# A decoder layer on eight cores: VectorE's order in the feed-forward loop

### What is the reference?

```python
x = x + attention(layernorm(x), ...)
x = x + cross_attention(layernorm(x), ctx_1024, ...)
# feed-forward, on xt = layernorm(x)
Wg, Wu, Wd = (dequant_nvfp4(packed, scales) for each of gate, up, down)
gate = einsum('th,nh->tn', xt, Wg)
up = einsum('th,nh->tn', xt, Wu)
gelu = tanh(0.7978845608028654 * (gate + 0.044715 * gate ** 3)) * gate * 0.5 + gate * 0.5
inter = gelu * up
x = x + einsum('tn,hn->th', inter, Wd)
```

### What was edited?

VectorE's instructions in the loop stay the same ones, in another order. At chunk 0 the gated product comes ahead of `weights(2, 1)`, and `weights(1, 2)` goes behind `g_lo`. In every chunk the low part of the gate weights goes from between the gated product and `g_lo` to behind `g_lo`, and the scaling of the next chunk's down weights, which stood at the end of the chunk before, takes its place.

```diff
             lo_of_ffn(1, 0)
             weights(2, 0)
             lo_of_ffn(1, 1)
-            weights(2, 1)
 
             for f in range(NF):
                 dve.wait_ge(s_gelu, f + 1)
                 dve.wait_ge(s_up, f + 1)
                 dve.tensor_tensor(gated[:, f % 2, :], gated[:, f % 2, :], bank[2 + f % 2][:, :], ALU.mult).then_inc(s_gated, 1)
                 if f == 0:
+                    weights(2, 1)
+                elif f + 1 < NF:
+                    weights(f + 1, 2)
+                dve.wait_ge(s_ghi, f + 1)
+                dve.tensor_tensor(g_lo[:, f % 2, :], gated[:, f % 2, :], g_hi[:, f % 2, :].bitcast(F32),
+                                  ALU.subtract).then_inc(s_glo, 1)
+                if f == 0:
                     weights(1, 2)
                 if f + 2 < NF:
                     lo_of_ffn(f + 2, 0)
-                dve.wait_ge(s_ghi, f + 1)
-                dve.tensor_tensor(g_lo[:, f % 2, :], gated[:, f % 2, :], g_hi[:, f % 2, :].bitcast(F32),
-                                  ALU.subtract).then_inc(s_glo, 1)
-                if f + 2 < NF:
                     lo_of_ffn(f + 2, 1)
                 if f + 3 < NF:
                     weights(f + 3, 0)
                     weights(f + 3, 1)
                 if f + 1 < NF:
                     lo_of_ffn(f + 1, 2)
-                if f + 2 < NF:
-                    weights(f + 2, 2)
                 if 0 < f <= STEPS * len(LATE_DECODED):
                     decoding_step(LATE_DECODED[(f - 1) // STEPS], (f - 1) % STEPS)
```

### What does the profiler show before the change?

One profiled execution on the slowest core, in us unless ns is written; L12 is line 12 of the kernel. 1 busy time (PEld: TensorE's weight loads), 2 busy tenths in 40 slices (PEclk: granted clock), 3 DMA queues, 4 the chain that ended last, 5 costly groups with the idle time before them and its releaser, 6 DMA issues.

```text
span 360.8 us, 6024 instructions; the slowest of 8 cores (359.3 to 360.8 us)
## 1 busy us (share of the span) xinstructions
PE 353.1 (98%) x2162; PEld 310.6 (86%) x2162; DVE 313.5 (87%) x627; ACT 197.7 (55%) x348; POOL 85.4 (24%) x58
## 2 busy tenths in 40 slices
PE   8999999999999999999999999899999999999996
PEld 8878788888888888887776889799999999999995
DVE  4999999889998878887798588999999999999963
ACT  2457565766557565574785635555544444445530
POOL 0054355532455313440675302000000000000000
PEclk9999999999999999999999999999999999999999
DMA  6997644346334263212101000001000111000001
GB/s 171 296 282 115 194 119 118 80 99 140 109 104 129 76 198 110 89 36 76 51 22 37 3 2 29 31 29 31 29 31 30 38 42 40 29 31 0 2 0 58
DMA packets 13853, 28.04 MB, mean 78 GB/s; under 512 B 1664, under 2 KB 4480, under 8 KB 13824
## 3 DMA queue, kind: packets, MB, share of 16 engines
q1 hardware_dynamic: 13824, 27.66, 27.5%
HBM read 27.13 MB, written 0.52 MB: 77 GB/s over the span
## 4 chain that ended last, share of the span: by engine, by line
PE 86%; DVE 6%; DMA 3%; issue 2%; SPq 1%; ACT 1%; DVEq 0%
PE bank L443 23%; PE bank L444 22%; PE bank L445 22%; PE bank L528 3%; DMA x_others<-x_in 3%; PE bank L575 2%; PE bank L704 2%; PE bank L556 2%; PE bank L557 2%; PE bank L559 2%; DVE w_f L1159 1%; PE bank L591 1%; PE bank L580 1%; PE bank L570 1%; PE bank L571 1%
## 5 line engine op out<-in xcount | busy, mean ns | idle before, releaser
L444 PE MATMUL bank<-xT,w_hi 128*128 128x256 f32 x252 | 70.9, 281 | 0.0
L445 PE MATMUL bank<-xT,w_lo 128*128 128x256 f32 x252 | 70.8, 281 | 0.0
L443 PE MATMUL bank<-xT,w_hi 128*128 128x256 f32 x252 | 70.8, 281 | 0.0
L770 ACT ACTIVATE w_hi<-w_f 128x1024 fp32r<-128x1024 f32 x48 | 50.5, 1056 | 30.0 <-DVE w_f L1159 29.0
L397 POOL TENSOR_TENSOR wh_lo<-wqk_raw,wh_hi 128x1024 fp32r<-128x1024 f32 x15 | 36.0, 2403 | 109.0 <-ACT wh_hi L770 90.7
L1165 DVE TENSOR_TENSOR w_lo<-w_f,w_hi 128x1024 fp32r<-128x1024 f32 x45 | 54.8, 1219 | 0.5 <-ACT w_hi L770 0.5
L443 PEld LDWEIGHTS bank<-xT,w_hi 128*128 128x128 f32 x252 | 47.6, 189 | 0.5
L444 PEld LDWEIGHTS bank<-xT,w_hi 128*128 128x128 f32 x252 | 47.4, 188 | 0.5
L445 PEld LDWEIGHTS bank<-xT,w_lo 128*128 128x128 f32 x252 | 47.7, 189 | 0.0
L443 PE MATMUL bank<-xT,wh_hi 128*128 128x256 f32 (+1 forms) x132 | 44.1, 334 | 0.4 <-DVE wh_lo L1044 0.2
L445 PE MATMUL bank<-xT,wh_lo 128*128 128x256 f32 (+1 forms) x132 | 44.1, 334 | 0.0
(11 more groups left out here) (152 smaller groups left out, 818.3 us busy)
## 6 DMA issues: line engine op xcount, KB each, us to landing
wqk_raw<-wqk_in SPq DMA_DIRECT2D x16, 512.0 KB, 4.3
wv_raw<-wv_in SPq DMA_DIRECT2D x16, 256.0 KB, 6.8
wo_raw<-wo_in SPq DMA_DIRECT2D x16, 256.0 KB, 3.8
scales_gu<-scales_gu_in SPq DMA_DIRECT2D x16, 256.0 KB, 3.5
packed<-codes_in SPq DMA_DIRECT2D x15, 192.0 KB, 5.6
x<-x_in SPq DMA_DIRECT2D x2, 256.0 KB, 3.3
x_others<-x_in SPq DMA_DIRECT2D x2, 256.0 KB, 9.5
rope_t<-rope_in SPq DMA_DIRECT2D x1, 512.0 KB, 11.1
```

The lines of the kernel that those rows point to most:

```text
L443: pe.matmul(dst, hi, rhi, start=first, stop=False)
L444: pe.matmul(dst, hi, rlo, start=False, stop=False)
L445: return pe.matmul(dst, lo, rhi, start=False, stop=last)
L770: act.activation(dst, src, ACT.Copy).then_inc(done, 1)
```

### How fast was the old version?

| what | value |
|---|---|
| time, median of 3 runs | 363.44 us (362.63 to 381.25) |
| profiled execution, its own time | 362.98 us |
| its span, slowest core | 360.8 us |
| TensorE matmul busy | 353.1 us (98%) |
| VectorE busy | 313.5 us (87%) |
| ScalarE busy | 197.7 us (55%) |
| TensorE's granted clock | 0.998 to 1.0 of full speed on all cores |
| the chain that ended last | TensorE 86%, VectorE 6% |

### Faster or slower?

Run time went down by 0.93%.

The kernel after took 359.52 us (median; 359.31 to 360.05) against 363.11 us for the kernel before on the same chip: ratio 0.9907, with a 95% interval of 0.9896 to 0.9919. That is 3.6 us less by the medians and 3.4 us by the ratio, which leaves out one slow run of the kernel before (381.25 us) that its median still counts. The profiled execution has 357.2 us of span where there were 360.8. The granted clock was 1.0 on all eight cores.

The account below looks back on a forecast made before the run. The prediction took TensorE's pace (8.44 us a chunk) and VectorE's queue (8.70) to lie close together, with TensorE alone setting the pace afterwards. Removing 1.2 + 2.3 = 3.5 us took 363.44 to about 360.0 us, range 358.8 to 362.0.

Parts of the forecast that it names:

- 2.28 us more: Feed-forward part, down products 0 to 12: twelve chunks took 103.56 us, 2.28 us above 12 x 8.44; this excess should go.
- VectorE's period of 8.70 us: Gated product to gated product: should fall from 8.70 to about 8.48 us with a long decoding step, lower otherwise.
- no visible idle time: VectorE's queue in the feed-forward part: no idle time seen, with a period of 8.70 us against TensorE's 8.44.
- The wait of 1.2 us ahead of the first down product: TensorE's wait for g_lo ahead of down product 0: 1.2 us, all on the path, should go.
- the two terms: Feed-forward part: 1.2 us for the first wait plus 2.3 us for twelve chunks at TensorE's pace.
- If only the order counted and the 0.22 us stayed: VectorE's queue: alternative in which the pair's 0.22 us per chunk remains; gain about 1.2 us, to 362.2 us.
- start ahead by more than a microsecond: VectorE's queue starts ahead by more than a microsecond, so g_lo should come in time everywhere and TensorE alone set the pace.
- The low part of gate weights, now later: Behind g_lo: ends about 1.2 us after it, before the next gate product, which follows a 2.8 us down product; holds nobody.
- The feared slip of 0.2 us per chunk: Weights' low parts come late for the gate product and ScalarE's copies slip 0.2 us in each of 14 chunks: 366.2 us.
- 1.2 + 2.3 = 3.5 us: Whole forecast gain in the feed-forward part: 3.5 us, from 363.44 to about 360.0 us.
- spread thinly: Feed-forward part: the excess over TensorE's pace beyond the one named 1.2 us wait was said to be scattered over the chunks.

### Why was the prediction right?

The main cause: in the kernel before, VectorE's queue, and not TensorE, set the pace from about down product 4 to 11, counted from 0 (8.70 us a chunk in most chunks, against TensorE's own 8.44), and part of its period was no work. In every chunk the scaling of the down weights stood right behind the low part that frees its buffer, and the second started 1.36 us after the first, where 1.14 us is the distance of neighbours that don't wait for each other. Taking that pair apart alone, with the decoding step of the chunk put between the two and nothing else changed, brought the kernel before from 362.92 to 360.79 us. In the traces that is 2.0 of the 3.6 us by which the new kernel's down product 12 comes earlier, counted from the first matmul of the feed-forward part. Putting one such pair into the new kernel, at other weights, cost it 2.0 us (361.53 against 359.52).

The rest, 1.6 us, comes from `g_lo` standing earlier in the queue, and it is earned once and not in every chunk. With the pair apart, it needs both moves: with chunk 0 in its old order the low part behind `g_lo` added nothing (360.87 us, in the trace the same as with the pair taken apart alone), and with the low part back ahead of `g_lo` chunk 0's new order gave 0.6 us of the 1.6 (360.49 us).

Point by point:

- TensorE needs 8.44 us for a chunk and took 2.28 us more than that over twelve chunks; this was to go. It went: in the new kernel the eleven chunks from the second down product on took 92.84 us, 8.44 each. But the term was 2.13 us and not 2.28 (103.39 us became 101.26): the prediction counted from a held matmul's own start to an unheld row of the chain, which begins 0.17 us behind its matmul's start.
- VectorE's period of 8.70 us was to fall to 8.48 with a long decoding step. It measured 8.47.
- VectorE was said to have no visible idle time. It had: in each pair of the kernel before, the low part's row ends at 236.30 us and the scaling's starts at 236.44, and over 73 us VectorE was busy for 71.94. The new kernel's VectorE was busy for all 73.
- The wait of 1.2 us ahead of the first down product was said to lie on the path in full. In the new kernel it does, and it is larger: down product 0 came 1.50 us earlier, because 0.26 us more of the wait was hidden in the held matmul's row (0.50 us instead of 0.24). With chunk 0 alone in its old order the new kernel took 360.87 us, 1.35 us more. But the prediction added the two terms as if each stood by itself, and this one doesn't. The new order in chunk 0 alone, on the old kernel, gave 362.52 against 362.92 us, an interval that reaches to no gain at all, and 0.2 us in the trace: TensorE came to the second down product and waited 0.9 us there for `g_lo`, and its waits for it summed to 2.6 us where they had been 2.7. The sum came out because the change did both.
- If only the order counted and the 0.22 us stayed, the gain was to be about 1.2 us. With one pair put back the new kernel gained 1.4 us by the ratio and 1.3 in the trace. The size held, but not the reason: 0.2 of it is chunk 0's order, and 1.14 us is the low part that no longer stands ahead of `g_lo`, its own length once.
- `g_lo` was to start ahead by more than a microsecond. At chunk 1 it started at 237.75 us instead of 239.31, 1.56 us earlier: 1.14 for the low part of gate weights that went behind it, and the rest for two pairs taken apart before it. The down product that needs it started 1.64 us earlier (238.75 instead of 240.39), so nearly all of this head start was needed: with that low part back ahead of `g_lo` the new kernel had one wait, at chunk 1, its down product 12 came 1.0 us later, and it took 360.49 us.
- The low part of gate weights, now later, was to hold nobody. In the new kernel no wait of TensorE in the feed-forward part names it, in the matmuls' rows or the weight loads'. The feared slip of 0.2 us per chunk, which would have given 366.2 us, didn't appear.
- The sum was 1.2 + 2.3 = 3.5 us. In the traces it was 1.50 + 2.13 = 3.63 us; the two terms missed in opposite directions, so that the sum is closer than its parts. The time fell by 3.6 us by the medians and 3.4 by the ratio (0.9907, 0.9896 to 0.9919).

What was read too narrowly is where the 2.28 us sat. The matmuls' waits name one wait of 1.2 us, and the prediction called the rest "spread thinly". The weight loads' waits in the same trace name the culprit: 2.7 us in eight waits, all for `g_lo`.

### What carries over to other kernels?

Where two engines run nearly level (here 8.44 us a chunk and 8.70 in most), a wait taken away early is paid back later unless the slower queue is shortened too; so first compare the period of each engine's queue with the pace of the engine it feeds, and only then count waits. While a queue sets the pace, what shortens its period is earned in every chunk, and what moves one result ahead in the queue is earned once. In VectorE's queue, put an unrelated instruction between a producer and the instruction that waits for it; the shortest one tried here had a row of 0.35 us. And ask the weight loads' rows as well as the matmuls' for waits: the matmuls' rows hid seven of eight.

### What did the hardware show that was not expected?

- Two VectorE instructions that don't wait for each other overlap a little: rows of 1.22 us started 1.14 us apart. Where the second waited for the first, they were 1.35 to 1.36 us apart, so that the wait cost 0.22 us. One decoding step of 0.35 us between them, which moved the queue on by 0.27, was enough to make it vanish. The Trainium skill says in its page "VectorE: DVE Perf Modes", section "The DRAIN you can't avoid", that eight copies with a semaphore after each took as long as with one after the last only, so that the semaphore cost nothing extra there. These traces differ where the next instruction waits for the one right ahead, by 0.22 us each, and the measurement decides.
- Where a down product had waited for `g_lo`, its first matmul of 512 columns stood in the chain with up to 0.51 us instead of 0.24, even where the matmuls' waits named nothing: 325.97 us in the kernel with chunk 0's new order alone is one such row (0.49).
